# Attention's context tiles widened to 128 rows, the cross exponential made one instruction, plain queries mapped on ScalarE

## What was changed

The context's key transpose takes all 128 rows and writes 128 columns, and the low context values are multiplied over 128 rows, the upper 64 rows of them being zero. The cross exponential was four ACT instructions that read PSUM, subtracted the maximum as a bias and accumulated a sum; now a DVE instruction adds the negated maximum and writes SBUF, one ACT instruction takes the exponential in place, and a DVE reduction forms the four sums. The plain queries' scale and shift go from DVE to ACT. The order of the work on ACT and DVE is altered beside that, and the waits follow.

```diff
@@ PE @@
 def transpose_k(n, p):
     done(pe, g_u, n)
-    done(pe, d_qT, n)
+    done(pe, a_qT, n)
     for t in range(ST):
         nc.tensor.transpose(T1[:, t * P:(t + 1) * P], raw[:, p, UK + t, :], idt[:, :])
-    nc.tensor.transpose(T1[:, S:KT], raw[0:SC, p, UKX, :], idt[0:SC, 0:SC]).then_inc(mm_kT, 1)
+    nc.tensor.transpose(T1[:, S:S + P], raw[:, p, UKX, :], idt[:, :]).then_inc(mm_kT, 1)
...
 def scores_self(n, p, h):
...
     else:
-        done(pe, a_ex, n - 1)
+        done(pe, d_xs, n - 1)
...
 def pv_cross(n, p, vg):
...
     nc.tensor.matmul(T1[:, :], vx_hi[:, vg, :], both, start=True, stop=False)
-    nc.tensor.matmul(T1[:, :], vx_lo[0:SC, vg, :], both[0:SC], start=False, stop=True).then_inc(mm_xo, 1)
+    nc.tensor.matmul(T1[:, :], vx_lo[:, vg, :], both, start=False, stop=True).then_inc(mm_xo, 1)
@@ ACT @@
+def read_q(n, p):
+    done(act, mm_qT, n)
+    done(act, mm_s1, n - 2)
+    nc.scalar.activation(qT[:, p, 0, :, :].rearrange("p h s -> p (h s)"), T1[:, :], ACT.Identity, bias=qmap[:, 1:2],
+                         scale=qmap[:, 0:1]).then_inc(a_qT, 1)
...
 def exp_cross(n, p):
-    done(act, d_mx, n)
-    done(act, d_plx, n - 2)
-    for j in range(PJ):
-        last = nc.scalar.activation(probx[:, p, j, :], S0[:, j * SC:(j + 1) * SC], ACT.Exp,
-                                    bias=nmx[:, p, 4 + j:5 + j], accum_out=lsum[:, p, 4 + j:5 + j])
-    last.then_inc(a_ex, 1)
+    done(act, d_xs, n)
+    nc.scalar.activation(probx[:, p, :, :], probx[:, p, :, :], ACT.Exp).then_inc(a_ex, 1)
...
     if live(n0): square_q(n0, par(0), 1)
+    if live(n0 - 1): read_q(n0 - 1, par(1))
     if live(n0 - 3): high_px(n0 - 3, par(3), 3)
...
-    if live(n0 - 3): high_p(n0 - 3, par(3), 3)
     if live(n0 - 1): key_maps(n0 - 1, par(1))
     if live(n0 - 2): exp_cross(n0 - 2, par(2))
+    if live(n0 - 3): high_p(n0 - 3, par(3), 3)
@@ DVE @@
 def low_vx(n):
     done(dve, a_vxh, n)
-    nc.vector.scalar_tensor_tensor(vx_lo[:, g, :], T0[:, D:2 * D], VSCALE / WSCALE, vx_hi[:, g, :], ALU.mult,
+    nc.vector.scalar_tensor_tensor(vx_lo[0:SC, g, :], T0[0:SC, D:2 * D], VSCALE / WSCALE, vx_hi[0:SC, g, :], ALU.mult,
                                    ALU.subtract).then_inc(d_vx, 1)
...
-def read_q(n, p, k):
-    o, s, r = (T1, mm_qT, d_qT) if k == 0 else (T0, mm_qxT, d_qxT)
...
+def read_qx(n, p):
+    done(dve, mm_qxT, n)
+    done(dve, mm_sx, n - 2)
+    nc.vector.tensor_scalar(qT[:, p, 1, :, :].rearrange("p h s -> p (h s)"), T0[:, :], qmap[:, 2:3], qmap[:, 3:4],
+                            ALU.mult, ALU.add).then_inc(d_qxT, 1)
...
+def shift_x(n, p):
+    done(dve, d_mx, n)
+    nc.vector.tensor_tensor(probx[:, p, :, :], S0[:, 0:PJ * SC].rearrange("p (j c) -> p j c", c=SC),
+                            nmx[:, p, 4:8].rearrange("p (j o) -> p j o", o=1).to_broadcast([P, PJ, SC]), ALU.add
+                            ).then_inc(d_xs, 1)
+
+def sums_x(n, p):
+    done(dve, a_ex, n)
+    nc.vector.tensor_reduce(lsum[:, p, 4:8], probx[:, p, :, :], AX.X, ALU.add).then_inc(d_sumx, 1)
+
 def sums(n, p):
-    done(dve, a_ex, n)
+    done(dve, d_sumx, n)
+    done(dve, a_e1, n)
     done(dve, g_norm, n - 2)
...
-    if live(n0 - 1): read_q(n0 - 1, par(1), 1)
+    if live(n0 - 1): read_qx(n0 - 1, par(1))
     if preps and n0 > 0: sum_heads(preps[-1])
-    if live(n0 - 1): read_q(n0 - 1, par(1), 0)
     if live(n0): squares_q(n0, par(0))
+    if live(n0 - 5): clip_out(n0 - 5, par(5))
+    if live(n0): variances_q(n0, par(0))
+    if live(n0 - 5): round_out(n0 - 5, par(5))
+    if live(n0 - 2): maxima(n0 - 2, par(2), 2)
+    if live(n0): squares(n0, par(0))
+    if live(n0 - 2): shift_x(n0 - 2, par(2))
+    if live(n0): variances_k(n0, par(0))
     if live(n0): low_vx(n0)
-    if live(n0): squares(n0, par(0))
-    if live(n0): variances_q(n0, par(0))
-    if live(n0 - 5): clip_out(n0 - 5, par(5))
-    if live(n0 - 2): maxima(n0 - 2, par(2), 2)
-    if live(n0 - 5): round_out(n0 - 5, par(5))
-    if live(n0): variances_k(n0, par(0))
...
     if live(n0 - 1): maxima(n0 - 1, par(1), 1)
+    if live(n0 - 2): sums_x(n0 - 2, par(2))
     if live(n0 - 2): sums(n0 - 2, par(2))
...
 nc.vector.memset(raw[:, :, UKX, :], 0.0)
+nc.vector.memset(vx_lo[SC:P, :, :], 0.0)
```

More of the change, by code:

```diff
@@ L241, in build @@
         ld_pT = [sem("ld_pT0"), sem("ld_pT1")]
[L242 to L245, removed]
+        a_qT, a_q0, a_sq1, a_q1, a_sqk, a_v, a_vxh, a_x, a_kT, a_e0, a_e1, a_ex, a_ph, a_phx, a_core, a_xo = (
+            sem("a_" + n) for n in "qT q0 sq1 q1 sqk v vxh x kT e0 e1 ex ph phx core xo".split())
+        d_v, d_vx, d_ssq, d_ss, d_varq, d_var, d_qxT, d_m0, d_m1, d_mx, d_rl, d_pl, d_plx, d_clip, d_cq, d_x1, d_xs, d_sumx = (
+            sem("d_" + n) for n in "v vx ssq ss varq var qxT m0 m1 mx rl pl plx clip cq x1 xs sumx".split())
         g_rstdq, g_uq, g_rstd, g_u, g_normx, g_norm = (sem("g_" + n) for n in "rstdq uq rstd u normx norm".split())
@@ L618, in shared_up @@
                 if m == 1:
-                    done(pe, a_ex, STEPS - 1); done(pe, a_e0, STEPS - 1)
+                    done(pe, d_xs, STEPS - 1); done(pe, a_e0, STEPS - 1)
                     done(pe, f_a, 0)
@@ L927, in tick @@
                         scale_out(n0 - 5, par(5), 1, group(5))
+                        read_q(n0 - 1, par(1))
                         high_px(n0 - 3, par(3), 3)
@@ L1150, in maxima @@
                     done(dve, s, n)
-                    if k == 2:
-                        done(dve, a_ex, n - 2)
                     nc.vector.tensor_reduce(nmx[:, p, j:j + rows], o[:, 0:rows * w].rearrange("p (r w) -> p r w", w=w), AX.X,
@@ L1228, in tick @@
                     if g == 0:
-                        for k in (1, 0): read_q(n0 - 1, par(1), k)
+                        read_qx(n0 - 1, par(1))
                         whole_out(n0 - 5, par(5))
                         maxima(n0 - 2, par(2), 2)
+                        shift_x(n0 - 2, par(2))
                         low_p(n0 - 3, par(3))
@@ L1234, in tick @@
                         for k in range(2): maxima(n0 - 1, par(1), k)
+                        sums_x(n0 - 2, par(2))
                         sums(n0 - 2, par(2))
@@ L1239, in tick @@
                         maxima(n0 - 1, par(1), 2)
-                        sums(n0 - 1, par(1))
+                        shift_x(n0 - 1, par(1))
                         low_p(n0 - 2, par(2))
                         low_px(n0 - 2, par(2))
+                        sums_x(n0 - 1, par(1))
+                        sums(n0 - 1, par(1))
                         best(0, 0, NE, 1)
```

## The program it belongs to

```python
q  = _ln(fp8_linear(ln_out, wq),  qln_w, qln_b)      # plain queries, b s g 2 d
k  = _ln(fp8_linear(ln_out, wk),  kln_w, kln_b)
v  = fp8_linear(ln_out, wv)
core = _gqa(q, k, v)                                 # softmax over 256 keys
qx = _ln(fp8_linear(ln_out, wqx), qxln_w, qxln_b)    # cross queries
kx, vx = split(einsum('bsi,oi->bso', cond, w_kv_x))  # cond: 64 context tokens
kx = _ln(kx, kxln_w, kxln_b)
xout = _gqa(qx, kx, vx)                              # softmax over 64 keys
catq = _div_clamp_fp8(concat([core, xout]), proj_smooth)
x = x + tanh(g_xattn) * (einsum('bsi,oi->bso', catq, wproj) * scale)
x = x + tanh(g_ffn) * moe_and_shared_ffn(layernorm(x))
```

## The kernel as it stood

| | |
|---|---|
| median of three runs | 986.9 us (985.69 to 990.2) |
| the profiled execution's own time | 986.67 us |
| its span in the trace | 984.9 us |
| granted TensorE clock, mean | 0.949 of full speed |
| PE busy | 843.6 us (86%) |
| DVE busy | 785.4 us (80%) |
| ACT busy | 753.4 us (76%) |
| POOL busy | 734.1 us (75%) |

### One profiled run, no edit

How to read it: one execution, slowest core, us unless ns; L and a number is a source line. 1 busy time by engine, 2 the same in 40 slices (tenths; PEclk the granted TensorE clock), 3 DMA queues, 4 the chain that set the end, 5 groups by cost and what they waited for, 6 DMA issues and landing times.

```text
span 984.9 us, 21132 instructions
## 1 busy us (share of the span) xinstructions
PE 843.6 (86%) x6406; PEld 617.9 (63%) x6406; DVE 785.4 (80%) x1790; ACT 753.4 (76%) x2433; POOL 734.1 (75%) x570
## 2 busy tenths in 40 slices
PE   0366899999999999999999999999995488886594
PEld 0254577787787787777877877877872254543252
DVE  8899889888888988889898898888878877542256
ACT  3387799999999999999999999999986323332131
POOL 4497899899889979989988998998873353335341
PEclk9797799999999999999999999999998799998599
DMA  9422332333333422522423423333377235678342
GB/s 252 114 86 65 89 68 55 68 68 75 70 63 75 80 53 55 100 53 56 98 53 64 90 53 68 65 75 72 61 164 170 84 82 138 154 166 160 95 137 86
DMA packets 226348, 90.64 MB, mean 92 GB/s; under 512 B 202592, under 2 KB 219968, under 8 KB 226304
## 3 DMA queue, kind: packets, MB, share of 16 engines
q1 hardware_dynamic: 218448, 77.77, 35.7%
q0 software_dynamic: 7856, 12.33, 5.9%
HBM read 31.88 MB, written 10.22 MB: 43 GB/s over the span
## 4 chain that ended last, share of the span: by engine, by line
PE 65%; DVE 14%; ACT 6%; issue 5%; another core or an unknown queue 4%; DMA 3%; POOL 2%; SPq 1%; DVEq 0%; ACTq 0%; POOLq 0%
PE S L513 11%; PE A L418 8%; PE A L419 8%; PE T L484 5%; PE JB L543 5%; PE S L501 5%; PE VB L410 3%; PE VB L412 2%; PE VB L411 2%; DMA psrc<-w_lo 2%; PE T L534 2%; ACT zq L770 1%; DVE zq L1080 1%; PE A L410 1%
## 5 line engine op out<-in xcount | busy, mean ns | idle before, releaser
L1621 POOL TENSOR_TENSOR rstd<-var,mhalf 128x8 f32<-128x8 f32 (+1 forms) x128 | 191.2, 1510 | 67.0 <-DVE var L1195 66.6
L418 PE MATMUL A<-w_hi,xq 128*128 128x256 f16 (+1 forms) x1024 | 186.7, 249 | 36.0 <-DVE v_lo L1169 20.6
L419 PE MATMUL A<-w_lo,xq 128*128 128x256 f16 (+1 forms) x1024 | 186.6, 249 | 0.0
L1181 DVE TENSOR_SCALAR qT<-T,qmap 128x512 f32<-128x512 f32 x128 | 103.4, 809 | 62.3 <-PE T L484 62.3
L513 PE MATMUL S<-kT,qT 128*128 128x256 f32 x512 | 141.0, 399 | 4.5 <-ACT kT L877 2.3
L1153 DVE TENSOR_REDUCE nmx<-S 128x2 f32<-128x512 f32 (+1 forms) x192 | 114.8, 598 | 22.5 <-PE S L513 22.3
L418 PEld LDWEIGHTS A<-w_hi,xq 128*128 128x128 f16 x1024 | 101.2, 99 | 46.7 <-issue 30.5
L888 ACT ACTIVATE prob<-S,nmx 128x256 f32<-128x256 f32 x256 | 119.6, 484 | 10.8 <-DVE nmx L1153 9.6
L1688 POOL TENSOR_TENSOR raw<-raw,rstd 128x1024 f32<-128x1024 f32 x64 | 126.5, 1976 | 0.0
L1672 POOL TENSOR_TENSOR prob<-prob,rl 128x1024 f32<-128x1024 f32 x64 | 121.0, 1891 | 0.0
L513 PEld LDWEIGHTS S<-kT,qT 128*128 128x128 f32 x512 | 89.7, 193 | 38.9 <-issue 14.3
(11 more groups left out here) (250 smaller groups left out, 2447.1 us busy)
## 6 DMA issues: line engine op xcount, KB each, us to landing
stage<-wallT SPq DMA_DIRECT2D x8, 1024.0 KB, 5.1
yd<-pT SPq DMA_DIRECT2D x46, 128.0 KB
wp<-wpT POOLq DMA_DIRECT2D x1, 2048.0 KB, 30.9
zd<-zr SPq DMA_DIRECT2D x8, 256.0 KB, 2.4
out<-xs SPq DMA_DIRECT2D x8, 256.0 KB
xs<-x SPq DMA_DIRECT2D x1, 1792.0 KB, 21.0
raw<-w13T SPq DMA_DIRECT2D x2, 704.0 KB, 5.0
sq<-w13T SPq DMA_DIRECT2D x2, 704.0 KB, 4.4
```

Of the source, the lines that this page charges most:

```text
L418: nc.tensor.matmul(o, l, w_hi[:, c, col:col + n], start=(c == 0), stop=False)
L419: last = nc.tensor.matmul(o, l, w_lo[:, c, col:col + n], start=False, stop=(c == HC - 1))
L1181: nc.vector.tensor_scalar(qT[:, p, k, :, :].rearrange("p h s -> p (h s)"), o[:, :], qmap[:, 2 * k:2 * k + 1], qmap[:, 2 * k + 1:2 * k + 2] ...
L1621: return nc.gpsimd.tensor_tensor(dst, src, mhalf[:, 0:n], ALU.pow)
```

## Expected

The prediction took PE to bound the steady attention: 0.4 us a tick saved over some 60 ticks gives 24 us, with the ramp and feed-forward part unchanged. It forecast 963 us, range 951 to 977.

## Measured

New time over old: 1.243, so slower.

The changed kernel takes 1227.2 us (median of 10 runs, 1222.0 to 1232.4) beside 987.0 us for the kernel before (10 runs); the ratio is 1.243, 95% interval 1.240 to 1.246. The prediction was 963 us, 951 to 977.

What follows compares the result with a forecast made beforehand.

Steps and rivals of the forecast that it cites:

- PE sets the pace: In the steady attention, PE was said to be the bound, busy 514.65 of 520 us at full clock, 50 ticks of 10.4 us.
- the wide tiles take 0.4 to 0.5 us a tick from it: On PE, at the low cross-value matmul and key transpose: dropping half-row tiles saves 0.4 to 0.5 us a tick.
- ACT gives up 1.2 us of exponentials: On ACT: four exponentials, 1.2 us a tick, and their accumulator reads go for about 1.3 us of new work; no second bound.
- DVE's work does not change: On DVE: one query map of 0.8 us goes, two passes of about 0.4 us come; no net change.
- POOL keeps its work of 9.4 us a tick: On POOL: work stays 9.4 us a tick; ticks with the sequence's norms hold PE up, 0.1 us a tick on average.
- the earlier query variance fills most of its idle time of 1 us: On POOL, ahead of the reciprocal root: most of about 1 us idle a tick becomes usable as the variance comes earlier.
- The other side: ACT's late query map between two uses of T1 stalls PE 0.6 us a tick; about 999 us; chance of slower 0.06.

## Looking back

### Why the prediction was wrong

The main cause of the 240 us is one line of order on ACT that the prediction did not price: the high copy of the self probabilities was moved from ahead of the key maps and the cross exponential to behind them. With that line alone put back the kernel took 1036.5 us instead of 1227.2, so 191 of the 240 us are its doing. Put behind the exponential, the copy waits for PE's cross scores, DVE's maxima and DVE's shift. DVE's two low copies wait for it, and behind them, in DVE's fixed order, stand the maxima that ACT needs and the low values that PE needs before its next projection. The work of four engines, which had overlapped, became one chain around each tick, 14.4 us long instead of 10.4.

Most of the loss in that chain is not the wait itself. So late, the low copies meet POOL's multiplies of the queries and keys, and then DVE or POOL stands until the other is done: the large low copy took 2627 ns instead of 1216, the small one 1044 instead of 416. With the late order kept and POOL's multiplies cut to one column both copies had their old lengths and the kernel took 1086.4 us (one run), 141 us less; that is an upper bound, since POOL also had less work in that run. The Trainium skill ("SBUF — State Buffer", section "SBUF: two separate sides") says that a DVE instruction with two SBUF inputs and a POOL instruction that reads SBUF hold a shared pair of ports in turn, each for its whole length. The trace agrees for the multiply: the copy released 0.5 us after the multiply had begun ended 1.1 us after the multiply did. It does not agree for POOL's large root, though that reads SBUF too: in the kernel before, the low copy began 0.9 us into a root of 1.75 us and kept its 1.22 us.

The prediction's steps, one by one:

- PE sets the pace, and the wide tiles take 0.4 to 0.5 us a tick from it, 24 us in all. The size on PE was right: the stretch from the first cross-value matmul to the output projection fell from 1.6 to 1.3 us, and that around the key transpose by another 0.2. Its worth was not. The wide tiles alone gave 7.6 us (980.2 against 987.8). In that run ACT was busy 512.68 of 520 us, and the chain of waits ran through POOL's roots and multiplies as well as through PE, so other engines stood right behind PE and the gain turned into waiting; which of them held it is not shown.
- ACT gives up 1.2 us of exponentials and the reads of four sums beside, for about 1.3 us of new work, and stops being a second bound. This term was mis-sized. The reads of the sums run under the next exponential: in the kernel before the four exponentials of one tick start 0.29 us apart, so all of it occupied ACT for 1.16 us. The new exponential and the query map occupy 0.33 and 0.66 us. The gain is 0.17 us a tick, and ACT's busy time fell from 10.17 to 10.0 us a tick (370.24 of 400 us, over 37 ticks, with ACT's order put back and the loop's head moved). The starts of the four in the timeline of the kernel before, the last line being what came next on ACT:

```profile
411.44 0.33 ACT L896 ACTIVATE probx<-S,nmx 128x64 f32<-128x64 f32 x1
411.63 0.22 ACT L896 ACTIVATION_READ_ACCUMULATOR probx<-S,nmx 128x1 f32 x1
411.73 0.34 ACT L896 ACTIVATE probx<-S,nmx 128x64 f32<-128x64 f32 x1
...
412.60 0.52 ACT L871 ACTIVATE v_hi<-A,vscale 128x256 f16<-128x256 f32 x1
```

- DVE's work does not change. That held for the instructions added and taken away, but not for the time that DVE stood: about 2.0 us a tick went into the two low copies.
- POOL keeps its work of 9.4 us a tick, and the earlier query variance fills most of its idle time of 1 us. This step failed too. With ACT's order put back and the loop's head moved, the idle time ahead of POOL's large root fell to 0.59 us a tick (21.8 us over 37), but POOL's small root now stood beside DVE's low copies and took 2097 ns instead of 1252, so that POOL was busy 10.1 us a tick (375.27 us over 37). The small root in the kernel before (160 to 680 us) and in that kernel (300 to 700 us):

```profile
L1621 POOL TENSOR_TENSOR rstd<-var,mhalf 128x3 f32<-128x3 f32 x50 | 62.6, 1252 | 0.0
```
```profile
L1640 POOL TENSOR_TENSOR rstd<-var,mhalf 128x3 f32<-128x3 f32 x37 | 77.6, 2097 | 0.7
```

  Putting DVE's order back did not help: 1232.3 us (one run) with ACT's late copy, 1042.8 us without it, beside 1227.2 and 1036.5.
- The other side was expected from the query map on ACT, with PE stalled before the key transpose. The time did end on the slower side, but PE's long wait was for the low values of DVE, 2.8 us a tick, and not for the map.

A second cause of 22 us could not be read from the diff: the head of ACT's loop came to lie at another place of its program, and each later pass began with 3.2 us of ACT standing while instructions were loaded. With 70 idle waits ahead of ACT's program, which put the head back in its place, the kernel with ACT's order restored went from 1036.5 to 1014.6 us.

What stays open are the last 27 us over the kernel before (1014.6 against 987.8), in which the 7.6 us of the wide tiles are already counted. The split exponential, the query map on ACT and DVE's new order are in that kernel together and were not run apart. The trace says where the time goes: counted from one large low copy to the next, the eight ticks of a sequence took 86.8 us against 83.7 before, and 2.2 of the 3.1 us more lie in two of the ticks that hold the sequence's norms (11.86 and 11.85 us, where they took 10.75). In these two, beside POOL's work on the norms, DVE's clip of the output took 1.08 and 1.30 us instead of 0.42 and its query variance 1.00 instead of 0.16, while the rounding behind the clip fell from 0.93 to 0.41. That these meetings with POOL cost the 27 us is argued and not shown.

### What to carry to other kernels

In a software pipeline with fixed engine orders, price every moved line as you would a new instruction: ask what it now waits for, and which engine waits behind what comes after it. Before counting on a faster engine, look for the next one by its occupied time, start to start in the timeline, since summed durations count what overlaps twice. When an instruction of unchanged shape gets longer, look at what the other engine ran at its start and its end.

### What was not expected of the hardware

- DVE's copy with two SBUF inputs and POOL's multiply stood for each other in full (2627 ns against 1216, and 1.81 us against 0.82 for POOL's small multiply). Beside POOL's roots the low copy kept its 1.2 us, and it was the small root that grew, from 0.85 us where it met no copy to 2.1.
- The place of a loop's head in ACT's program cost 3.2 us a pass: 51 packets of instruction loads against 21 with the head moved by 35 instructions, and 22 us of the kernel's time.
- PE's granted clock, 1.00 of full speed over the steady attention before, was 0.90 on the mean after the change, where PE waited 2.8 us a tick; its 256-column matmuls took 329 ns on the mean instead of 272. With ACT's copy put back the clock was 0.99 again.
